# Preparing edge lists in a four-layer graph kernel: counts from step rows, scaling moved to ScalarE, own loops first, biases on GpSimd

**Profiler page.** How to read it: one execution, slowest core, us unless ns; L and a number is a source line. 1 busy time by engine, 2 the same in 40 slices (tenths; PEclk the granted TensorE clock), 3 DMA queues, 4 the chain that set the end, 5 groups by cost and what they waited for, 6 DMA issues and landing times.

```text
span 4433.1 us, 100015 instructions
## 1 busy us (share of the span) xinstructions
PE 3354.8 (76%) x21526; PEld 2647.5 (60%) x21770; DVE 3978.6 (90%) x16619; ACT 2111.3 (48%) x6875; POOL 2831.0 (64%) x2804
## 2 busy tenths in 40 slices
PE   2887862999979888888887599967666577756666
PEld 1333212999976555555554488866666566756666
DVE  8888996999977999999999699968888699979999
ACT  0000001777745555555555355547666577743332
POOL 0000002777757888888887566658898688866664
PEclk9767986999989999999999799989999899988997
DMA  9300003555542222222221366647677688867775
GB/s 366 123 1 1 0 0 65 167 167 168 168 129 72 84 78 81 83 83 75 83 83 42 125 199 196 195 149 236 232 238 238 219 281 285 286 208 233 232 233 177
DMA packets 369016, 673.83 MB, mean 152 GB/s; under 512 B 66028, under 2 KB 70118, under 8 KB 368754
## 3 DMA queue, kind: packets, MB, share of 16 engines
q1 hardware_dynamic: 329746, 593.07, 40.5%
q0 software_dynamic: 39008, 78.21, 7.3%
HBM read 438.49 MB, written 232.57 MB: 151 GB/s over the span
## 4 chain that ended last, share of the span: by engine, by line
DVE 36%; PE 23%; issue 17%; POOL 15%; ACT 4%; DVEq 2%; DMA 2%; POOLq 1%; ACTq 0%; SPq 0%
POOL rows_in L600 7%; POOL pow_out L621 7%; DVE arena L1461 5%; DVE bn L1372 5%; PE bank L803 4%; PE bank L801 4%; ACT arena L939 3%; DVE nb L1393 2%; PE bank L783 2%; PE bank L780 2%; PE bank L775 2%; DVE arena L1579 2%; DVE arena L1364 2%; DVE mv L1379 2%; DVE arena L1354 2%
## 5 line engine op out<-in xcount | busy, mean ns | idle before, releaser
L621 POOL TENSOR_TENSOR pow_out<-pow_in,powers 128x4 f32<-128x4 f32 (+1 forms) x592 | 915.8, 1547 | 486.6 <-DVE pow_in L1388 444.8
L600 POOL DMA_INDIRECT rows_in<-y,idx_now x588 | 621.6, 1057 | 142.7 <-issue 106.8
L930 ACT ACTIVATE arena<-bank,scale_all 128x128 f32<-128x128 f32 x1960 | 562.1, 372 | 284.8 <-PE bank L764 280.6
L764 PE MATMUL bank<-rows_in,arena 128*128 128x128 f32 x3920 | 563.3, 290 | 140.2 <-DMA rows_in<-y,idx_now 106.4
L764 PEld LDWEIGHTS bank<-rows_in,arena 128*128 128x128 f32 x3920 | 508.3, 203 | 169.1 <-issue 167.4
L803 PE MATMUL bank<-straight,arena 128*128 128x128 f32 x3136 | 489.0, 287 | 88.1 <-DVE arena L1432 76.4
L1461 DVE TENSOR_SCALAR arena<-arena,pow_out,nb 128x128 f32<-128x128 f32 x1176 | 492.0, 482 | 0.3 <-issue 0.2
L600 POOL DMA_INDIRECT rows_in<-x,idx_now x392 | 411.0, 1048 | 97.0 <-issue 94.3
L939 ACT COPY arena<-bank 128x512 f32<-128x512 f32 x490 | 293.3, 598 | 361.6 <-PE bank L783 361.2
L803 PEld LDWEIGHTS bank<-straight,arena 128*128 128x128 f32 x3136 | 457.7, 204 | 12.0
L562 POOL DMA_INDIRECT over_rows<-in_x_dram,over_idx_now x1 | 1.2, 1178 | 721.2 <-issue 721.2
(11 more groups left out here) (284 smaller groups left out, 9005.2 us busy)
## 6 DMA issues: line engine op xcount, KB each, us to landing
arena<-y SPq DMA_DIRECT2D x388, 256.0 KB
arena<-spill_even SPq DMA_DIRECT2D x294, 256.0 KB
arena<-spill_odd SPq DMA_DIRECT2D x294, 256.0 KB
y<-arena SPq DMA_DIRECT2D x291, 256.0 KB
x<-arena SPq DMA_DIRECT2D x194, 256.0 KB
arena<-x SPq DMA_DIRECT2D x194, 256.0 KB
spill_even<-arena SPq DMA_DIRECT2D x1, 25344.0 KB, 67.6
spill_odd<-arena SPq DMA_DIRECT2D x1, 25344.0 KB, 132.3
```

Source lines behind the costliest of these rows:

```text
L600: pool.indirect_dma_start(rows_in[:, k.slot, t, :], None, SOURCE[ph], bass.IndirectOffsetOnAxis(ap=idx_now[:, k.slot, t:t + 1], axis=0)).t ...
L621: pool.tensor_tensor(pow_out[:, j.slot, lo:hi], pow_in[:, j.slot, lo:hi], exponents[:, lo:hi], ALU.pow).then_inc(stage["powered"], 1)
L764: last = nc.tensor.matmul(sub(sum_bank(ph, k), a), hot_of(k, a // 2)[:, a % 2 * P:(a % 2 + 1) * P], rows_in[:, k.slot, a // 2, :], start=T ...
L930: last = nc.scalar.activation(sub(u[:, k.s3, :], a), sub(sum_bank(ph, k), a), ACT.Copy, scale=scale_col(SCALE[ph][0], k, a))
```

**Old kernel.**

| | before |
|---|---|
| median of 3 runs | 4421.64 us |
| the profiled execution's own time | 4434.83 us |
| span of its profile | 4433.1 us |
| busy: PE, DVE, ACT, POOL | 3354.8, 3978.6, 2111.3, 2831.0 us |
| 100 to 350 us: PE, DVE, ACT, POOL busy; granted clock | 204.91, 216.83, 0, 0 us; 0.72 |
| 520 to 600 us: PE, DVE, ACT, POOL busy; granted clock | 68.95, 80.00, 0, 0 us; 1.00 |

**Task.**

```python
edge_index = jnp.stack([src, dst])       # 6,250 pairs both ways, and one loop for each node
agg_sum = jax.ops.segment_sum(x[nbr], tgt, num_segments=n)
deg = jax.ops.segment_sum(jnp.ones(...), tgt, num_segments=n)
agg = agg_sum / jnp.maximum(deg, 1.0)[:, None]
out = jax.nn.relu(x @ Wl + bl + agg @ Wr + br)
...
deg_isqrt = jnp.where(deg > 0, jax.lax.rsqrt(jnp.maximum(deg, 1.0)), 0.0)
```

**Modification.** Own loops are counted ahead of the column lists. In both loops ScalarE writes step rows, sign(i - low - 0.5), where VectorE wrote one-hots, so that products give sums over steps; three fp32 step matrices turn these into counts once, behind the loops. The part of an edge's code is scaled onto the tile's one-hot by ScalarE (one of four by VectorE), and no longer onto the seat's one-hot. The biases are split on GpSimd. The degrees and roots come ahead of the spill lists, whose codes are taken apart inside their loop, eight columns at a time. The scale of a spill has a semaphore of its own.

```diff
+            # GpSimd, behind its constants
+            pool.wait_ge(s_weights_out, 1)
+            pool.tensor_tensor(weights_T[:, 7, :], weights_T[:, 7, :], ident[:, :], ALU.add)
...
+            for i, row in BIAS.values():
+                pool.memset(total_, 0.0)
+                then(pool.tensor_copy(left, rows_bc[:, row, :]))
+                for n in range(3):
+                    then(pool.tensor_copy(piece, left))
+                    then(pool.tensor_copy(whole, piece))
+                    then(pool.tensor_tensor(left, left, whole, ALU.subtract))
+                    then(pool.tensor_scalar(whole, whole, ident[:, n:n + 1], None, ALU.mult))
+                    then(pool.tensor_tensor(total_, total_, whole, ALU.add))
+                for a in range(A):
+                    last = pool.tensor_copy(bias_parts[:, i, a, :], total_)
+                then(last)
...
             # TensorE, own loops, now ahead of the columns
+                pe.wait_ge(s_own_hot, j + 1)
+                pe.wait_ge(s_own_low, j + 1)
+                nc.tensor.matmul(bank[6][:, 0:COLS], hot_lane[:, slot, :], hot_col[:, slot, :], start=first, stop=True,
+                                 skip_group_check=True).then_inc(s_own_hist, 1)
...
             # TensorE, one column
+                    pe.wait_ge(halved[l], c + 1)
                     for h in range(2):
-                        nc.tensor.matmul(bank[4 + l][:, h * TILES:(h + 1) * TILES], halves[:, h * P:(h + 1) * P], hot,
+                        nc.tensor.matmul(bank[4 + l][:, h * TILES:(h + 1) * TILES], low[:, h * P:(h + 1) * P], hot,
...
-                    for h in range(2):
-                        last = nc.tensor.matmul(bank[2 + l][:, h * TILES:(h + 1) * TILES], in_seat[:, l, slot, h, :],
-                                                in_group[:, l, slot, :], start=first and h == 0, stop=True,
-                                                skip_group_check=True)
-                    last.then_inc(placed[l], 1)
+                    pe.wait_ge(parted[l], c + 1)
+                    nc.tensor.matmul(bank[2 + l][:, 0:TILES], in_seat[:, l, slot, :], in_part[:, l, slot, :],
+                                     start=first, stop=True, skip_group_check=True)
+                    nc.tensor.matmul(bank[2 + l][:, TILES:2 * TILES], in_seat[:, l, slot, :], in_rest[:, l, slot, :],
+                                     start=False, stop=True, skip_group_check=True).then_inc(placed[l], 1)
...
+            pe.wait_ge(s_heights, 1)
+            step_up, end_plus, end_minus = (steps_to[:, n, :] for n in range(3))
+            # 2 fp32 products of 392 columns and 8 of 196, then s_steps
...
             # ScalarE
+            def own_below(j, slot, first=False):
+                if not first:
+                    act.wait_ge(s_own_hist, j - (HOT - 1))
+                nc.scalar.activation(hot_lane[:, slot, :], iota_f[:, 0:P], ACT.Sign, bias=own_low[:, bass.ds(j, 1)]
+                                     ).then_inc(s_own_low, 1)
...
+            def part_column(c, slot, first=False):
+                at_ = bass.ds(c, 1)
+                for l in range(2):
+                    if not first:
+                        act.wait_ge(placed[l], c - (RING - 1))
+                    nc.scalar.activation(in_inside[:, l, slot, :], iota_f[:, :], ACT.Sign, bias=inside_low[l][:, at_]
+                                         ).then_inc(halved[l], 1)
+                for l in range(2):
+                    act.wait_ge(in_hot[l], c + 1)
+                    last = nc.scalar.activation(in_part[:, l, slot, :], in_group[:, l, slot, :], ACT.Copy,
+                                                scale=part_hi[l][:, at_])
+                    if l:
+                        last.then_inc(parted[l], 1)
+                    else:
+                        nc.scalar.activation(in_rest[:, l, slot, :], in_group[:, l, slot, :], ACT.Copy,
+                                             scale=part_lo[l][:, at_]).then_inc(parted[l], 1)
...
+            for l in range(2):
+                act.wait_ge(placed[l], deals * (2 * PR))
+                nc.scalar.copy(heights[l][:, 0:2 * TILES], bank[4 + l][:, 0:2 * TILES])
+            act.wait_ge(s_own_hist, EJ)
+            nc.scalar.copy(heights[2][:, 0:COLS], bank[6][:, 0:COLS]).then_inc(s_heights, 1)
...
             # VectorE, own loops, now ahead of the columns
-                V.tensor_scalar(hot_lane[:, slot, :], iota_f[:, 0:P], own_lane[:, bass.ds(j, 1)], None, ALU.is_equal)
                 V.tensor_scalar(hot_col[:, slot, :], col_f[:, :], own_col[:, bass.ds(j, 1)], None,
                                 ALU.is_equal).then_inc(s_own_hot, 1)
...
             # VectorE, one column
                     V.tensor_scalar(in_group[:, l, slot, :], iota_f[:, 0:TILES], group[l][:, at_], None, ALU.is_equal)
-                    V.tensor_scalar(in_inside[:, l, slot, :], iota_f[:, :], inside[l][:, at_], None,
                                     ALU.is_equal).then_inc(in_hot[l], 1)
+                V.tensor_scalar(in_rest[:, 1, slot, :], iota_f[:, 0:TILES], group[1][:, at_], part_lo[1][:, at_],
+                                ALU.is_equal, ALU.mult)
...
-                    V.tensor_scalar(in_seat[:, l, slot, 0, :], iota_f[:, 0:P], rank[l][:, at_], part_hi[l][:, at_],
-                                    ALU.is_equal, ALU.mult)
-                    V.tensor_scalar(in_seat[:, l, slot, 1, :], iota_f[:, 0:P], rank[l][:, at_], part_lo[l][:, at_],
-                                    ALU.is_equal, ALU.mult).then_inc(seated[l], 1)
+                    V.tensor_scalar(in_seat[:, l, slot, :], iota_f[:, 0:P], rank[l][:, at_], None,
+                                    ALU.is_equal).then_inc(seated[l], 1)
```

More of the change, by code:

```diff
@@ L218, in build @@
         group = [prep(KP), prep(KP)]
-        inside = [prep(KP), prep(KP)]
+        inside_low = [prep(KP), prep(KP)]
         part_hi = [prep(KP), prep(KP)]
@@ L225, in build @@
         bits = [prep(KP).bitcast(I32) for _ in range(6)]
-        over_packed = [[prep(KP), prep(KP)], [prep(KP), prep(KP)]]
-        own_lane, own_col = prep(EJ), prep(EJ)
-        hist = [prep(COLS), prep(COLS), prep(COLS)]
+        own_low, own_col = prep(EJ), prep(EJ)
+        hist = [prep(COLS), prep(COLS)]
+        heights = [src_f, dst_f, place_f]
+        steps_to = prep(BLK).rearrange("p (i k) -> p i k", k=P)
+        bias_room = prep(BLK)
         deg_gcn, root = prep(COLS), prep(COLS)
@@ L297, in build @@
              "spill_clean", "wait_alone"))
[L298 to L301, removed]
+        in_hot, halved, parted, prefixed, ranked, seated, placed = (
+            [sem(f"{n}{l}") for l in range(2)] for n in
+            ("list_hot", "list_halved", "list_parted", "prefixed", "ranked", "seated", "placed"))
+        s_own_known, s_own_low, s_columns, s_heights, s_steps, s_own_steps, s_biases, s_bias = (sem(n) for n in (
+            "own_known", "own_low", "columns_known", "heights_out", "steps_taken", "own_steps_taken", "biases",
+            "bias_step"))
+        over_matched, over_turn, over_landed, over_scaled, over_summed, over_out, over_added, over_chosen, over_cleared = (sem(n) for n in (
+            "over_matched", "over_turn", "over_landed", "over_scaled", "over_summed", "over_out", "over_added", "over_chosen", "over_cleared"))
         class Blk:
@@ L525, in _ @@
             pool.memset(ident[:, :], 0.0)
+            pool.memset(steps_to[:, 0:3, :], 0.0)
             pool.memset(inv_n[:, :], 1.0 / N)
@@ L545, in _ @@
                                pattern=[[-1, P]], channel_multiplier=1)
+            pool.affine_select(out=steps_to[:, 0, :], in_=steps_to[:, 0, :], compare_op=ALU.not_equal, fill=1.0, base=-1,
+                               pattern=[[-1, P]], channel_multiplier=1)
+            pool.affine_select(out=steps_to[:, 1, :], in_=steps_to[:, 1, :], compare_op=ALU.not_equal, fill=1.0, base=P - 1,
+                               pattern=[[-1, P]], channel_multiplier=1)
+            pool.affine_select(out=steps_to[:, 2, :], in_=steps_to[:, 2, :], compare_op=ALU.not_equal, fill=-1.0, base=P - 1,
+                               pattern=[[-1, P]], channel_multiplier=1)
@@ L546, in _, with then @@
             pool.iota(over_key[:, 0, 0:1], [[0, 1]], base=0, channel_multiplier=1).then_inc(s_pool, 1)
             pool.wait_ge(s_pool, 2)
+            pool.affine_select(out=steps_to[:, 0, :], in_=steps_to[:, 0, :], compare_op=ALU.not_equal, fill=-1.0, base=0,
+                               pattern=[[-1, P]], channel_multiplier=1)
             pool.tensor_copy(lane[:, :], over_key[:, 0, 0:1]).then_inc(s_const, 1)
+            split = [0]
+            def then(ins):
+                split[0] += 1
+                ins.then_inc(s_bias, 1)
+                pool.wait_ge(s_bias, split[0])
@@ new lines, in _ @@
+            pool.wait_ge(s_const, 1)
+            pool.wait_ge(s_weights, 16 * 22)
+            pool.wait_ge(s_weights_out, 1)
```

(186 more changed lines are left out.)

52 lines of the change are left out of this document (12 added, 40 removed).

**Effect.** The kernel now needs 4.0% less time.

The kernel takes 4245.28 us after the change (4240.04 to 4248.41, 4 runs) against 4423.13 us before on the same chip, a ratio of 0.9595 (95% interval 0.9582 to 0.9608): 178 us off. In the profiled executions the spans differ by 190.2 us; that of before was itself some 12 us above its median.

A forecast was written before the change was run, and what follows sets the result against it. Three preparation stages run one behind the other, two held by VectorE, one by its round trip with TensorE. Savings of 68 + 50 + 38, about 156 us, gave 4,265 us, range 4,222 to 4,305 us.

The forecast's parts named there:

- Column loop: Loop over 128 columns ahead of the first layer: from 2.68 to 2.15 us a column, about 68 us off.
- ScalarE's sum: Column loop: ScalarE's five operations a column, at 297 ns for 128 wide, take some 1.8 us, so it nearly binds.
- the halt: Column loop before the change: a halt at each loop turn, on top of 2.68 us a column; no size given.
- Own loops: Stage of 500 steps, about 204 us: ScalarE's sign sets 0.29 us a step; 58 off, less 8 for waiting and setup.
- Tail: End of the preparation: biases, write of the scales and smaller spill lists, against about 5 us added; about 38 us off.
- The layers behind are unchanged: Everything after the preparation: claimed to stay as it was, with no gain or loss in the sum.
- The way to the other side: ScalarE operations at some 0.60 us: columns 3.0 us, own loop 300 us, time about 4,520 us; chance of slower 0.03.

**Why the prediction was right, and which sizes were off.**

The forecast was 4,265 us, faster, in a range of 4,222 to 4,305 us; the kernel took 4245.28 us. The mechanism was right: three stages of the preparation ran one behind the other on VectorE, or on VectorE and TensorE in turn, and what they lost came off the end (193.8 us ahead of the first layer in the traces, 178 us by the medians).

The main cause is the loop over the 128 columns, from which writes went from VectorE to ScalarE: it is 113.9 us shorter. With only this loop's work put back on VectorE the kernel took 4436.06 us. In that kernel VectorE's instructions for the last three passes are fetched anew as the loops turn; the changed kernel with 46 harmless one-element writes at the start of VectorE's program, which brings it into the same condition, took 4334.77 us. The difference, 101 us, is the column work's, somewhat over half of the gain; the other two stages are read from the traces, and no run put them back alone.

- **Column loop: forecast 68 us, measured 113.9 us. This was the mis-sized term.** The step was taken as 2.15 us, as VectorE's old 2.68 us less 0.7 us of writes, with 0.17 us coming back as waiting on TensorE's product, and it was 1.84 us; over 128 columns that is 40 us, most of the 46 us missed. ScalarE's sum had been put at 1.8 us, and that is what the step became: ScalarE is busy for 235.9 of 236.8 us and waits for nothing in the loop, while VectorE is busy for 207.9 us. (That ScalarE binds is read from the trace; no run gave it more work alone.) Two effects had no term in the sum. At each of six turns of the loop before VectorE halted, for 15.6 us in all, read as waits for its own instructions (34 packets of them came in the loop, 5 in the shorter one, which doesn't halt); the prediction named the halt and let it stand. And the granted clock went from 0.72 to 0.99, where TensorE was busy for 222.9 of 236.8 us instead of 289.8 of 350.7 us; keeping TensorE busy with idle products in the kernel before (clock 0.96) took 14 us off its loop.
- **Which part of the column change counts.** The changed loop takes 236.8 us. With the place rows put back on VectorE it was 247.5 us long, with the scaled seat rows put back 284.1 us, with both 347.8 us. VectorE had 245 us of work in either of the first two. With the seat rows put back it also waited 37.7 us for the product that it reads the ranks from; the place rows are written just ahead of that reading and fill the wait. Compared with the changed kernel with 94 one-element writes ahead, where the last three passes are not fetched anew (4233.09 us), the whole kernel was 40 us slower with the seat rows put back and 4 us slower, within the scatter, with the place rows put back. (With the seat rows put back the third last pass was fetched anew, but took the same time, 510.5 against 510.8 us.)
- **Own loops: forecast 50 us with the setup, measured 44.8 us.** The step was put at 0.29 us and is 0.293 us (146.8 us for 500). This was luck: 0.29 us was the duration of another ScalarE operation (297 ns), while the sign row lasts 389 ns and the next one starts some 0.1 us before it ends. The column loop started 158.0 us later than before, for 202.8 us that fell away behind it.
- **Tail: forecast 38 us, measured 35.2 us.** The biases on GpSimd end at 75 us, long before they are needed; the write of the scales runs under the lists; VectorE waits 3.9 us for the step products.
- **"The layers behind are unchanged" was wrong in its detail, and cost little by chance.** Their instructions are the same, but VectorE's program ahead of them is shorter, so that its loops lie elsewhere, and in the last pass VectorE's instructions were fetched anew as the loop turned: 57 packets of them instead of 12, 545.6 us instead of 525.3 us. The changed kernel with 94 one-element writes at the start of VectorE's program had 525.5 us and 12 packets in that pass again. The other passes came out 16.7 us shorter, 11.8 us of it the second last, and why is open: VectorE's halts there hardly differ between the two kernels, and with the 94 writes ahead 12.9 us of the 16.7 were lost again.
- **The way to the other side** was that each ScalarE operation costs 0.60 us, which would have made the kernel slower; in the column loop they came every 0.35 us (196 wide) to 0.40 us (256 wide).

The Trainium skill, page "ScalarE: Activation LUTs", section "What ACT_TABLE_LOAD costs", puts an activation with a pointer operand at about 280 ns and 0.833 ns an element, of which 93 ns overlap with the next. The trace agrees: 389 ns for 128, 446 ns for 196 and 496 ns for 256 elements, and by these figures a column would be an estimated 1.85 us; it took 1.84 us.

**What to carry to other kernels.**

Where two engines hand a result back and forth, look at which writes can fill a wait for the other engine: the same 245 us of VectorE work took 247.5 us with rows that could be written while TensorE's product was on its way, and 284.1 us with rows that needed its answer. The latter are the ones to move. An engine that takes the work over should be summed by the price of the very operation and width, and by how closely such operations follow each other, since it may set the step at once.

Before a small difference between two kernels is put down to what was edited, look at whether a loop elsewhere has begun to wait for its own instructions: a count of instruction packets and VectorE's idle time without a releaser, pass by pass, point to it, and a few harmless instructions ahead of it show what it costs.

**What the runs showed of the hardware.**

How far down its program a loop of VectorE lies can decide whether its instructions are fetched once or again and again as it turns. 46 one-element writes at the start, in time that VectorE spent waiting, made the kernel 89 us slower (4334.77 against 4245.28 us); 94 made it 12 us faster. In the passes hit, VectorE's instruction queue moved 56 to 60 packets instead of 10 to 15, of about 8.2 KB each (0.47 MB in 57; the second pass moves 64 in every kernel), and VectorE stood still for up to 5.4 us at a time. It doesn't always cost time: the first pass was fetched anew in the kernel before (59 packets, 573.8 us) and not in the changed one (14 packets, 574.2 us). The third last pass was even shorter where it was fetched anew with 46 writes ahead, 483.9 us against 506.1 us; but with the scaled seat rows put back on VectorE it was fetched anew as well (60 packets) and took 510.5 us, so that the fetching alone doesn't explain it, and this stays open.

The Trainium skill has the mechanism on its page "Runtime: NRT & Kernel Launch", section "Instruction fetch mechanics": a branch back to code outside the two blocks that are held forces a fetch. The packets here agree that loops are fetched anew. They are half as large on VectorE's queue as the 16 KiB that it gives for a block; whether two of them make up a block no run here shows.
